# First pair of batch chunks in blocks of a quarter, a quarter and a half; second pair in halves

**Profiler page.** How to read it: one execution, slowest core, us unless ns; L and a number is a source line. 1 busy time by engine, 2 the same in 40 slices (tenths; PEclk the granted TensorE clock), 3 DMA queues, 4 the chain that set the end, 5 groups by cost and what they waited for, 6 DMA issues and landing times.

```text
span 332.7 us, 4669 instructions
## 1 busy us (share of the span) xinstructions
PE 303.4 (91%) x1798; PEld 123.1 (37%) x1798; DVE 281.4 (85%) x172; ACT 49.2 (15%) x70; POOL 246.0 (74%) x195
## 2 busy tenths in 40 slices
PE   0198899989998989899999999999999999999996
PEld 0254455544443443233333333333333333333334
DVE  0039789899999999999999999999998979999110
ACT  1010002020111210110221201130220012020011
POOL 5667777777777897899979888979979587659200
PEclk9999999999999999999999999999999999999999
DMA  6264865748768988696898796925899995230000
GB/s 187 69 185 123 245 186 186 204 100 283 239 204 288 318 308 303 214 321 199 286 323 308 242 313 202 311 45 162 302 383 330 302 240 126 53 92 0 2 0 0
DMA packets 34160, 68.09 MB, mean 205 GB/s; under 512 B 5722, under 2 KB 14938, under 8 KB 34138
## 3 DMA queue, kind: packets, MB, share of 16 engines
q1 hardware_dynamic: 23418, 56.77, 51.1%
q10 hardware_dynamic: 6624, 9.96, 10.2%
q0 software_dynamic: 4096, 1.06, 4.1%
HBM read 55.51 MB, written 2.03 MB: 173 GB/s over the span
## 4 chain that ended last, share of the span: by engine, by line
PE 60%; DMA 15%; DVE 9%; POOL 8%; issue 6%; SPq 1%; DVEq 0%; POOLq 0%
PE acc L1025 52%; DMA fields_sb<-fields 11%; DVE vz L791 9%; POOL gathered L705 6%; PE factor L1037 2%; DMA fields<-gathered 2%; DMA gathered<-in_table,index 2%; PE factor L955 1%; PE factor L1032 1%; POOL pz L732 1%; PE acc L1021 1%; PE factor L1044 1%; DMA first_sb<-in_first_row 1%; PE acc L1037 1%; SPq L639 0%
## 5 line engine op out<-in xcount | busy, mean ns | idle before, releaser
L791 DVE TENSOR_TENSOR vz<-fields_sb,factor 128x1024 f32<-128x1024 f32 (+3 forms) x113 | 230.0, 2089 | 8.6 <-PE factor L955 5.4
L1025 PE MATMUL acc<-vz,w_sb 128*64 128x512 f32 (+1 forms) x1232 | 226.2, 503 | 10.9 <-DVE vz L791 9.0
L705 POOL DMA_INDIRECT gathered<-in_table,index x128 | 121.6, 950 | 39.7 <-issue 27.7
L1025 PEld LDWEIGHTS acc<-vz,w_sb 128*64 128x64 f32 x1232 | 84.7, 138 | 136.5 <-issue 90.5
L732 POOL TENSOR_TENSOR pz<-fields_sb,hidden 128x1024 f32<-128x1024 f32 (+1 forms) x52 | 117.9, 2293 | 19.8 <-DMA hidden<-relu_out 9.7
L1025 PE MATMUL acc<-pz,w_sb 128*64 128x512 f32 (+1 forms) x208 | 50.6, 579 | 0.2 <-POOL pz L732 0.2
L907 ACT ACTIVATE relu_out<-acc 128x512 f32<-128x512 f32 (+1 forms) x30 | 15.3, 511 | 149.0 <-PE acc L1025 117.2
L876 ACT ACTIVATE factor<-hidden 128x1024 f32<-128x1024 f32 (+1 forms) x23 | 20.2, 879 | 67.8 <-DMA hidden<-relu_out 40.0
L791 DVE TENSOR_TENSOR vz<-rotated,factor 128x2048 f32<-128x2048 f32 x12 | 26.9, 2279 | 0.5 <-DMA rotated<-fields 0.5
L1025 PEld LDWEIGHTS acc<-pz,w_sb 128*64 128x64 f32 x208 | 14.4, 137 | 29.9 <-issue 24.7
L841 DVE TENSOR_REDUCE feats<-relu_out 128x32 f32<-128x512 f32 (+1 forms) x30 | 17.1, 570 | 7.0 <-ACT relu_out L907 6.9
(11 more groups left out here) (37 smaller groups left out, 61.3 us busy)
## 6 DMA issues: line engine op xcount, KB each, us to landing
fields_sb<-fields SPq DMA_DIRECT2D x48, 512.0 KB, 4.9
rotated<-fields SPq DMA_DIRECT2D x24, 512.0 KB, 6.3
fields_sb<-fields SPq DMA_DIRECT2D x32, 256.0 KB, 3.9
hidden<-relu_out ACTq DMA_DIRECT2D x30, 256.0 KB, 6.2
own<-fields SPq DMA_DIRECT2D x6, 512.0 KB, 3.8
gathered<-in_table,index POOLq DMA_INDIRECT x128, 2.8
hidden<-relu_out ACTq DMA_DIRECT2D x16, 128.0 KB, 4.1
fields<-gathered SPq DMA_DIRECT2D x6, 256.0 KB, 5.0
```

Of the source, the lines that this page charges most:

```text
L705: nc.gpsimd.indirect_dma_start(gathered[:, pair % GRING, j, :], None, table, bass.IndirectOffsetOnAxis(ap=index[:, i:i + 1], axis=0)).then ...
L791: nc.vector.tensor_tensor(vz[:, at:at + nt, 0:cols].rearrange("p t (a n) -> p t a n", n=half), src[:, t:t + nt, col:col + cols].rearrange( ...
L1025: last = nc.tensor.matmul(acc_of(step, ab), w_sb[layer][:, kt, :], z[:, ab * half:(ab + 1) * half], start=start and j == 0, stop=stop and ...
```

**Old kernel.**

| what | before |
|---|---|
| median of three runs | 336.98 us |
| profiled execution, its time | 334.51 us |
| profiled execution, its span | 332.7 us |
| PE busy | 303.4 us (91%), 1798 matmuls |
| DVE busy | 281.4 us (85%), 172 instructions |
| POOL busy | 246.0 us (74%), 195 instructions |
| ACT busy | 49.2 us (15%) |
| DVE field products (L791) | 113 instructions, 230.0 us |
| PE contraction of DVE products (L1025) | 1232 instructions, 226.2 us |
| PE spreads (L955) | 68 instructions, 11.0 us |
| granted TensorE clock | full in every slice |
| chain that ended last | PE 60%, DMA 15%, DVE 9%, POOL 8%, issue 6% |

**Task.**

```python
x0 = xk = e                                   # [512, 32, 16]
for W in (W0, W1, W2):                        # [32, hk_1, 64]
    xk = relu(einsum('bmd,bhd,mhk->bkd', x0, xk, W))
    outs.append(sum(xk, axis=2))
h = concatenate([*outs, dense_ctx], axis=1)   # [512, 208]
h = maximum(h @ W_top1 + b_top1, 0)           # 512 wide
h = maximum(h @ W_top2 + b_top2, 0)           # 256 wide
y = h @ W_top3
```

**Modification.** Pair 0 becomes three blocks of 256, 256 and 512 columns, with 4, 4 and 8 gathers; pair 1 stays two blocks of 512 columns. So there are eleven blocks and 33 steps in place of 30. In the two 256-column blocks one VectorE product covers four tiles of 256 columns, where a half block's covers two of 512. Block 0 holds its own rows and the factors 0, 1 and 2 in one slot and makes three tiles in one product. The index array is permuted to fit. Order, spreads, GpSimd's shares, gather places and paces, and load order are new lists. In the cut diff, the lists `PACED` and `LOADS` are left out but for their first lines.

```diff
--- before.py
+++ after.py
@@ -30,10 +30,13 @@
 NARROW_PAIRS = 2
-BLOCKS = [(pair, half * N, N, half * GATHERS // 2, GATHERS // 2) for pair in range(NARROW_PAIRS) for half in range(2)]
+SHARES = [(4, 4, 8), (8, 8)]
+BLOCKS = [(pair, sum(shares[:n]) * PAIR // GATHERS, rows * PAIR // GATHERS, sum(shares[:n]), rows)
+          for pair, shares in enumerate(SHARES) for n, rows in enumerate(shares)]
 BLOCKS += [(pair, 0, PAIR, 0, GATHERS) for pair in range(NARROW_PAIRS, PAIRS)]
 LAST = len(BLOCKS) - 1
-HALVES = [b for b, block in enumerate(BLOCKS) if block[2] == N]
+NARROW = [b for b, block in enumerate(BLOCKS) if block[2] < PAIR]
+SMALL = [b for b, block in enumerate(BLOCKS) if block[2] < N]
 def stream(b):
@@ -59,9 +62,9 @@
-BEGUN = [(0, 0), (1, 0), (0, 1), (2, 0), (0, 2), (1, 1), (0, 3), (1, 2), (2, 1), (2, 2), (1, 3), (0, 4), (0, 5),
-    (2, 3), (1, 4), (1, 5), (2, 4), (0, 6), (2, 5), (0, 7), (1, 6), (1, 7), (0, 8), (2, 6), (2, 7), (0, 9), (1,
-    8), (1, 9), (2, 8), (2, 9)]
+BEGUN = [(0, 0), (1, 0), (0, 1), (2, 0), (1, 1), (0, 2), (2, 1), (0, 3), (1, 2), (0, 4), (1, 3), (2, 2), (2, 3), (0,
+    5), (1, 4), (0, 6), (2, 4), (1, 5), (1, 6), (2, 5), (0, 7), (2, 6), (0, 8), (1, 7), (1, 8), (0, 9), (2, 7), (2,
+    8), (0, 10), (1, 9), (1, 10), (2, 9), (2, 10)]
 INSIDE = {}
@@ -71,33 +74,35 @@
 BURST = (1, 2, 3)
-SPREAD = [(1, 0), (2, 3), (1, 4), (1, 5), (1, 9)]
-HALF = [(2, 0), (1, 2), (2, 2), (1, 3), (2, 4), (1, 7), (2, 7)]
-POOL_TILES = {(1, 0): 0, (2, 0): 0, (1, 1): 1, (2, 1): 0, (1, 2): 0, (2, 2): 0, (1, 3): 0, (2, 3): 3, (1, 4): 1,
-    (1, 5): 5, (2, 4): 3, (2, 5): 4, (1, 6): 4, (1, 7): 3, (2, 6): 4, (2, 7): 5, (1, 8): 6, (1, 9): 4, (2, 8): 3,
-    (2, 9): 6}
-FIRST_GATHERS = 21
-GATHERS_IN = {(0, 1): (2,), (0, 2): (11,), (1, 1): (1,), (0, 3): (7,), (0, 4): (24,), (0, 5): (15,), (2, 3): (2,
-    0, 1), (1, 4): (2,), (1, 5): (10, 0, 0, 2, 0), (2, 4): (3, 0, 0), (0, 6): (2,), (2, 5): (7, 0, 0, 0), (1, 6):
-    (0, 1, 0, 2), (1, 7): (3, 4, 0), (0, 8): (8,)}
-PACED = {
...
-BEHIND_SPREAD = {10: 1, 11: 3, 15: 4, 24: 5, 26: 6, 36: 7, 43: 8, 45: 9, 55: 10, 61: 11, 80: 12, 85: 13, 93: 14}
-AFTER_ROW = (8,)
+SPREAD = [(2, 4), (1, 10), (1, 1), (2, 0), (2, 1), (1, 4), (1, 0), (1, 6), (2, 3), (2, 2), (1, 2), (1, 3), (1, 5)]
+HALF = [(2, 5), (1, 8), (1, 7), (2, 8)]
+POOL_TILES = {(1, 0): 0, (2, 0): 0, (1, 2): 0, (2, 2): 0, (1, 3): 0, (2, 3): 0, (1, 4): 0, (2, 4): 4, (1, 5): 1, (1,
+    6): 5, (2, 5): 3, (2, 6): 4, (1, 7): 5, (1, 8): 3, (2, 7): 5, (2, 8): 5, (1, 9): 5, (1, 10): 4, (2, 9): 4, (2,
+    10): 6, (1, 1): 0, (2, 1): 0}
+FIRST_GATHERS = 22
+GATHERS_IN = {(0, 1): (0,), (0, 2): (4,), (0, 3): (13,), (0, 4): (5,), (0, 5): (26,), (0, 6): (14,), (2, 4): (1, 1,
+    0, 1), (1, 5): (2,), (1, 6): (8, 0, 0, 2, 0), (2, 5): (0, 1, 0), (0, 7): (1,), (2, 6): (10, 0, 1, 0), (0, 8):
+    (2,), (1, 7): (0, 0, 2, 0, 3), (1, 8): (1, 0, 2), (0, 9): (6,), (2, 7): (0, 0, 0, 0, 0), (2, 8): (0, 0, 0, 0,
+    0), (0, 10): (0,), (1, 9): (0, 0, 0, 0, 0), (1, 10): (0, 0, 0, 0), (2, 9): (0, 0, 0, 0), (2, 10): (0, 0, 0, 0,
+    0, 0)}
+PACED = {
...
+BEHIND_SPREAD = {}
+AFTER_ROW = (4,)
 TURN_LEAD, TURN_STEP = 4, 1
@@ -114,15 +119,15 @@
 IN_FLIGHT = 3
 IN_FLIGHT_DIRECT = 3
-LOADS = [('scratch', 0), ('fields', 0), ('scratch', 1), ('operands', 1), ('fields', 1), ('scratch', 2),
...
+LOADS = [('scratch', 0), ('fields', 0), ('scratch', 1), ('operands', 1), ('fields', 1), ('scratch', 2), ('operands',
...
 OWN, ACROSS = -1, L0TILES
-DIRECT_FACTORS = [(OWN, 0), (1, 2), (3, ACROSS)]
+DIRECT_FACTORS = [(OWN, 0, 1, 2), (3, ACROSS)]
 def fields_order(b):
@@ -147,11 +152,13 @@
     layer, b = step
     if layer == 0:
         if b in DIRECT:
-            return [(0, 0, 1), (0, 1, 2), (0, 3, 1), (0, L0TILES, 1)]
+            return [(0, 0, 3), (0, 3, 1), (0, L0TILES, 1)]
         if apart(step):
             return [(0, t, 1) for t in range(L0TILES)]
-        return [(0, 0, 2), (0, 2, 2)]
-    units = [(0, t, 2) for t in range(0, TILES, 2)] if b in HALVES else [(0, 0, 3), (0, 3, 3), (0, 6, 2)]
+        return [(0, 0, 4)] if b in SMALL else [(0, 0, 2), (0, 2, 2)]
+    if b in SMALL:
+        return [(g, t, 4) for g in range(HHALF) for t in range(0, TILES, 4)]
+    units = [(0, t, 2) for t in range(0, TILES, 2)] if b in NARROW else [(0, 0, 3), (0, 3, 3), (0, 6, 2)]
     t = 0
     for nt in (SPLIT if step != BEGUN[-1] else SPLIT_LAST)[TILES - POOL_TILES[step]]:
         units.append((1, t, nt))
@@ -493,12 +500,15 @@
             _, col, cols, _, _ = BLOCKS[step[1]]
             return hidden[stream(step[1])][:, g, col:col + cols]
-        def slot_of(step, held):
+        def slots_of(step, held, count):
             g = next(e for e, of in enumerate(DIRECT_FACTORS) if held in of)
             half = BLOCKS[step[1]][2] // 2
             at = DIRECT_FACTORS[g].index(held) * half
-            return factor[FACTORS.index((step, g)) % FRING][:, :, at:at + half]
+            return factor[FACTORS.index((step, g)) % FRING][:, :, at:at + count * half]
+        def slot_of(step, held):
+            return slots_of(step, held, 1)
         def burst_banks(step):
@@ -631,7 +641,7 @@
                 for k, t in enumerate(order):
                     each = bass.AP(span.tensor, span.offset + MREP * t * cols,
                                    [[0, HROWS], [cols, MREP], [1, cols]])
-                    if b in HALVES and stream(b - 1) == s:
+                    if b in NARROW and stream(b - 1) == s:
                         sp.wait_ge(fields_in[s][t], landed(b - 1))
                     if k >= flying:
@@ -804,13 +814,9 @@
                     return
                 dve.wait_ge(own_copied, DIRECT.index(step[1]) + 1)
                 whole = own[stream(step[1])][:, col:col + cols].rearrange("p (a n) -> p a n", n=half)
-                if nt == 1:
-                    nc.vector.tensor_tensor(vz[:, at, 0:cols].rearrange("p (a n) -> p a n", n=half), whole,
-                                            slot_of(step, t), ALU.mult).then_inc(vz_ready, 1)
-                    return
-                both = factor[FACTORS.index((step, 1)) % FRING][:, :, :].rearrange("p a (t n) -> p t a n", t=2)
                 nc.vector.tensor_tensor(vz[:, at:at + nt, 0:cols].rearrange("p t (a n) -> p t a n", n=half),
-                                        whole[:, None, :, :].broadcast_to([P, nt, 2, half]), both,
+                                        whole[:, None, :, :].broadcast_to([P, nt, 2, half]),
+                                        slots_of(step, t, nt).rearrange("p a (t n) -> p t a n", t=nt),
                                         ALU.mult).then_inc(vz_ready, 1)
             def burst_product(step, t, nt, at):
@@ -1124,9 +1130,9 @@
     ids = np.array(inputs["ids"]).reshape(PAIRS, QUART, GATHERS, FIELDS)
-    for pair in {BLOCKS[b][0] for b in HALVES}:
-        ids[pair] = (ids[pair].reshape(2, 2, 2, GATHERS // 2, FIELDS).transpose(0, 2, 1, 3, 4)
-                     .reshape(ids[pair].shape))
+    for pair, _, _, begin, rows in [BLOCKS[b] for b in NARROW]:
+        batch = np.asarray(inputs["ids"]).reshape(PAIRS, 2, CHUNK, FIELDS)[pair]
+        ids[pair, :, begin:begin + rows] = batch[:, 2 * begin:2 * (begin + rows)].reshape(QUART, rows, FIELDS)
     ids = np.concatenate([ids[:NARROW_PAIRS].transpose(1, 3, 0, 2).reshape(P, NARROW_PAIRS * GATHERS),
                           ids[NARROW_PAIRS:].transpose(3, 1, 0, 2).reshape(P, (PAIRS - NARROW_PAIRS) * GATHERS)],
                          axis=1)
```

More of the change, by code:

```diff
@@ L71 @@
 BURST = (1, 2, 3)
-SPREAD = [(1, 0), (2, 3), (1, 4), (1, 5), (1, 9)]
-HALF = [(2, 0), (1, 2), (2, 2), (1, 3), (2, 4), (1, 7), (2, 7)]
-POOL_TILES = {(1, 0): 0, (2, 0): 0, (1, 1): 1, (2, 1): 0, (1, 2): 0, (2, 2): 0, (1, 3): 0, (2, 3): 3, (1, 4): 1,
-    (1, 5): 5, (2, 4): 3, (2, 5): 4, (1, 6): 4, (1, 7): 3, (2, 6): 4, (2, 7): 5, (1, 8): 6, (1, 9): 4, (2, 8): 3,
-    (2, 9): 6}
-FIRST_GATHERS = 21
-GATHERS_IN = {(0, 1): (2,), (0, 2): (11,), (1, 1): (1,), (0, 3): (7,), (0, 4): (24,), (0, 5): (15,), (2, 3): (2,
-    0, 1), (1, 4): (2,), (1, 5): (10, 0, 0, 2, 0), (2, 4): (3, 0, 0), (0, 6): (2,), (2, 5): (7, 0, 0, 0), (1, 6):
-    (0, 1, 0, 2), (1, 7): (3, 4, 0), (0, 8): (8,)}
-PACED = {12: 1, 13: 2, 14: 4, 17: 5, 18: 6, 19: 7, 20: 8, 22: 9, 24: 11, 25: 14, 26: 15, 28: 16, 29: 17, 30: 18,
[5 rows of a table removed]
-BEHIND_SPREAD = {10: 1, 11: 3, 15: 4, 24: 5, 26: 6, 36: 7, 43: 8, 45: 9, 55: 10, 61: 11, 80: 12, 85: 13, 93: 14}
-AFTER_ROW = (8,)
+SPREAD = [(2, 4), (1, 10), (1, 1), (2, 0), (2, 1), (1, 4), (1, 0), (1, 6), (2, 3), (2, 2), (1, 2), (1, 3), (1, 5)]
[5 more added lines that the diff above has]
+GATHERS_IN = {(0, 1): (0,), (0, 2): (4,), (0, 3): (13,), (0, 4): (5,), (0, 5): (26,), (0, 6): (14,), (2, 4): (1, 1,
[4 rows of a table added]
+PACED = {10: 1, 13: 2, 17: 3, 19: 4, 20: 5, 21: 6, 23: 7, 24: 8, 25: 9, 26: 11, 27: 12, 28: 13, 29: 14, 30: 15, 31:
[5 rows of a table added]
+BEHIND_SPREAD = {}
+AFTER_ROW = (4,)
 TURN_LEAD, TURN_STEP = 4, 1
@@ L115 @@
 IN_FLIGHT_DIRECT = 3
```

(8 more changed lines are left out.)

**Estimate beforehand.** Bounds: gathers until about 15 us, VectorE and TensorE nearly full to about 80 us, both without a gap from 160 us. Terms -7.5 + 1 + 1 + about 3 = -2.5 to -3.5 us; forecast 333.8 us, range 330.0 to 338.0 us.

**After the run.** The kernel now needs 2.8% more time.

The changed kernel takes 345.46 us in the median (343.37 to 348.83, 10 runs), the kernel before 335.4 us in the same measurement (334.62 to 337.06): a ratio of 1.0278, interval 1.025 to 1.0305. The profiled execution took 346.51 us with a span of 344.7 us, against 334.51 and 332.7 us.

What follows compares the result with a forecast made beforehand.

Steps and rivals of the forecast that it cites:

- The first matmul moves from 15.0 to about 10 us: At the start, four gathers fewer stand ahead of TensorE's first matmul, a gain of 5 us.
- VectorE's stream of field products is 7.5 us earlier: At the start, field products begin near 17.5 us instead of 24.92; some 1 us of that only moves to block 1.
- 75 ns for a 128-column matmul, and roughly half of TensorE's extra 6.5 us counts: In the small blocks and spreads, TensorE's added matmuls cost 6.5 us, about 3 us of it counting in the sum.
- VectorE's 1.2 us product: In the early stage this product sets the pace; TensorE needs about 1.0 us for it, hiding part of its extra work.
- The longer spread list adds 2 to 4 us of TensorE work: On TensorE, about 50 more matmuls, mostly narrow, at 0.16 us or less each: 2 to 4 us.
- The way to the other side: TensorE pays its full 6.5 us, hand-over waits appear at three added steps, only 5 us is won: about 339 us; slower 0.17.
- GpSimd's larger share: On GpSimd, the share grows from 52 to 54 tiles, taken as too little to count.

Runs made afterwards that it cites:

- the filler: The changed kernel with the GpSimd product and load order both moved, plus 20 overwritten 128-column matmuls on TensorE ahead of its first wait for the weights: 344.33 us.

**Why the prediction was wrong.**

**The earlier start was lost before the first 512 columns were through, and the new lists that came with the split cost more behind it.** In the profiled executions the first 512 columns end their third layer at 58.0 us in the changed kernel and at 50.7 us in the kernel before, although its first matmul comes 2.4 us earlier. Of these 7.3 us, 3.9 are one wait of TensorE for a GpSimd product that the new lists put behind 22 gathers: with six gathers fewer ahead of it the stretch ends 3.9 us earlier, and the kernel takes 343.2 for 345.5 us. The other 3.4 us stand with that product moved. TensorE is busy 3.8 us longer there than before and idle 2.5 us longer, for a start 2.9 us earlier; how much of that is the quarter width and how much the lists, no run tells. Behind this point the lag grows from 7.3 to 12.0 us.

The new lists are enough by themselves to make the kernel this slow: the kernel before with its halves kept and the changed kernel's lists behind its start takes 346.9 us against 335.7 us. Taking back two traits of these lists, the long list of full spreads and one place in the load order, gives back 5.7 of the 11 us (341.2 us). That does not clear the quarter blocks: with the old lists renumbered for them the kernel took 348.7 us. Each list was made for its own blocks, and both crossings may be slow for not fitting. The losses do not add up, since later waits swallow what an earlier part gained: with the GpSimd product moved, the kernel was 3.9 us ahead of the changed one at 54 us and level with it at 149 us. The forecast was 333.8 us, faster, with a range of 330 to 338 us; it went wrong in these steps.

- **"The first matmul moves from 15.0 to about 10 us" came to 12.6 us.** The last of the four gathers was issued at 7.48 us as foreseen, but it landed at 12.4 us, 5.0 us after the start of its issue, where the eighth gather before took 2.4 us. Two 512 KB weight loads were on the DMA engines then (their share was 0.92 from 5 to 10 us). With these loads issued later the gather landed at 9.8 us and the first matmul came at 9.95 us. The gain was priced from a gather that had no such company.
- **"VectorE's stream of field products is 7.5 us earlier" came to 3.2 us (21.77 for 24.92 us), and none of it lasted.** This was the whole gain of the sum, and the step that failed most. The product for the second quarter block was made at 35.2 us, behind 22 gathers in GpSimd's program; TensorE waited 3.9 us for it. The Trainium skill, in "Perfetto Trace Analysis", under the instruction of TensorE, calls ScalarE, VectorE and GpSimd strict first-in, first-out; the trace agrees, as the product came at 27.3 us once it stood behind 16 gathers. The prediction read that the new lists place the gathers, and never counted how many stand ahead of what TensorE needs first. Even with that place mended and the first matmul at 9.95 us, the first 512 columns were through at 55.3 us, against 50.7 us before. The quarter blocks gained nothing in any of these runs.
- **"75 ns for a 128-column matmul, and roughly half of TensorE's extra 6.5 us counts."** The rate was near at full clock (1.09 us for 16, 68 ns each), and TensorE's busy time grew by 7.2 us. But at 18 us the same 16 took 1.97 us, 123 ns each: TensorE ran at its low rate there, 1.2 GHz by its pace, until about 26 us. The kernel before starts at the low rate too (16 matmuls of 256 columns took 3.28 us at 20 us, 205 ns each against 126), but up to the end of its first 512 columns it has 294 matmuls, where the changed one has 500. The prediction had VectorE's 1.2 us product set the pace of the small blocks; the 16 matmuls that belong to one such product take less than that at full clock and more, 1.97 us, at the low one, so there the extra work had nothing to hide behind. Up to the end of the first 512 columns TensorE was busy 4.5 us longer than before.
- **"The longer spread list adds 2 to 4 us of TensorE work" was right as work and wrong as cost.** The spreads' busy time rose by 3.7 us (11.0 to 14.7). What they cost are waits: a full spread needs both factor banks free and stands in TensorE's order, so VectorE starts its next products late. With halves and the new lists, the lag grew by 4.4 us between 52 and 91 us, two waits of 1.9 us among it, and with the old spreads by 0.4 us. In the changed kernel the lag grew by only 1.0 us there, and its spreads were not tried alone. VectorE's idle time put down to contractions went from 1.0 to 11.0 us over the whole kernel, but the spreads do not explain that: 3.2 us of it stand behind the wait for GpSimd's product, and 5.3 us come behind 149 us, where 7.8 us remained in the kernel with halves and the old spreads.
- **The load order was left out of the sum.** A scratch write that waits for another block's last gather stood ahead of the field tiles needed next; in the changed kernel with the product moved, VectorE waited 3.2 us for them at 129 us. With the write behind the tiles the wait was gone. On the changed kernel the timed median did not move by it (345.0 for 345.5 us alone), so its price there is open; with halves kept, 4.4 us of lag at that place went.
- **The way to the other side was named, with 339 us, and its parts were TensorE's work and three more hand-overs.** The direction was right. TensorE's extra work did count, but the single waits from the lists were not among the parts: behind its first matmul TensorE was idle 7.2 us more than before.
- **GpSimd's larger share, "too little to count", was never tried alone.** It is among what is open: with the lists mended and the halves kept, 6.1 us remain over the kernel before, for one exchange of neighbouring steps, shares, gather places and paces together. It is open as well what quarter blocks would give in lists made for them.

**What to carry to other kernels.**

When a change brings new static orders, they are a change of their own: for each in-order queue, count what stands ahead of the item that the bottleneck needs next, and price the waits and not only the added work. Mark the trace at fixed points of the computation and follow the lag from mark to mark; a gain at 54 us that is gone at 149 us shows at once that another wait takes it. They also guard against another mistake: two kernels that end equally late (345.5 and 346.9 us) had lost their time at different places. A start won by fewer gathers was worth nothing here while transfers beside it delayed the gather and the first blocks ran at the low clock.

**What was not expected of the hardware.**

TensorE's granted clock fell to 0.54 to 0.61 after a 3.9 us wait; in the kernel before, with a 3.5 us wait put in, it was 0.72 to 0.85 around and after it. The Trainium skill, "TensorE: Matmul & The Clock Gate", Part 1, says that an idle TensorE goes back to half its clock; these two runs agree. Yet the low clock behind the wait cost nothing that the marks show: taking the 3.9 us wait out brought the first 512 columns forward by 3.9 us, and putting the 3.5 us wait in delayed them by 3.5 us.

What did cost time is how long TensorE stays at the low rate at the start, and that differs between executions. Equal starts of the kernel before gave 4.50, 5.47, 5.36 and 5.36 us for the same 32 matmuls at 26 us, and the slower three were 1.4 to 1.6 us late by the end of the next step. In the changed kernel 16 matmuls of 128 columns at 27 us took 1.09 us, and with the GpSimd product and the load order both moved 1.98 us. So a difference of 1 to 2 us between two single profiles at the start can be this alone.

The granted clock of the rows does not tell all. In the changed kernel it reads 1.00 at 18 us, where 16 matmuls take 1.97 us; with the filler ahead it reads 0.50 from 18 us on, and the same 16 take 1.97 us too. The same page of the Trainium skill, in "Seeing it yourself", says that records of the clock on this chip have been seen to be unreliable and asks for a cross-check; here the duration of equal matmuls is that check.

Filling TensorE's idle start with 6.25 us of work did not carry its clock through the small blocks: the records show it at half from 18 to 34 us, the first 512 columns ended 3.6 us later than without the filler, and the kernel took 344.3 us, 1.0 us more than without it, within the spread of the two.
